# Reciprocals of the softmax sums written by ScalarE to three quadrants, and the end of the last scan block split between GpSimd and VectorE

## The diff under test

In attention, ScalarE computes Exp(-Ln(sum)) three times, reading partitions 96 to 127 and writing to partitions 0 to 31, 32 to 63 and 64 to 95, behind the exponentials of units 6, 7 and 8 (the copy is behind unit 4, the Ln behind unit 5). The spreading matmul and its constant are gone, and VectorE multiplies by the reciprocals in SBUF. The ring keeps its length: the place "spread" behind unit 8 is gone, and an unused place "rest" stands behind "project" at unit 11, both released by the addition of the heads.

In the last scan block of an image, VectorE does the product with C and the fold of step 7. The second half of the sums goes to another bank (BB), and it is summed step by step: direct terms and steps 4 and 5, then the transpose of the first half, then steps 6 and 7, each behind its own fold. The first half's gate stands behind VectorE's fold.

```diff
-READ_SUMS = (4, 6, 8)
+READ_SUMS = (4, 5, 6, 7, 8)
...
-    behind = {8: ["spread"], 11: ["project"]}
+    behind = {11: ["project", "rest"]}
...
+        def y_bank(half, last):
+
+            return BB if half and last else YB
...
-                def spread_sums(J, bank, free):
-                    pe.wait_ge(s_rcp, J + 1)
-                    pe.wait_ge(s_red, free)
-                    nc.tensor.matmul(ps[0:96, bank, :], w("spread")[96:128, 0:96], rcp[96:128, :],
-                                     start=True, stop=True).then_inc(s_bc, 1)
...
-                    if u == 8 and not first:
-                        spread_sums(J - 1, *in_ring(b, j, "spread", real))
...
-                spread_sums(b * NJ + NJ - 1, RB3[0], tail + 1)
-                out_project(b * NJ + NJ - 1, RB3[1], tail + 2)
+                out_project(b * NJ + NJ - 1, RB3[0], tail + 1)
...
-                def direct(S, par, half):
+                def direct(S, par, half, last=False):
 
                     M = M0 + S
-                    pe.wait_ge(s_gate, 3 + 2 * M + half)
+                    bank = y_bank(half, last)
+                    if bank == YB:
+                        pe.wait_ge(s_gate, 3 + 2 * M + half)
+                    else:
+                        pe.wait_ge(s_dbx, START + M * 14 + 14)
...
+                def sum_last(S, par, t):
+
+                    M = M0 + S
+                    if t < L - 1:
+                        pe.wait_ge(s_fold, 7 * M + t)
+                    else:
+                        pe.wait_ge(s_fold7, b + 1)
+                    of = H[:, slot(t, par), :].rearrange("p (q n e) -> p q n e", q=RB, n=ST_N)
+                    to = ps[:, y_bank(1, True), 128 * (t % 4):128 * (t % 4) + 128].rearrange("p (q e) -> p q e", q=RB)
+                    for n in range(FOLDED):
+                        mm = nc.tensor.matmul(to, w("ident"), of[:, :, n, :], start=False,
+                                              stop=(t == L - 1 and n == FOLDED - 1))
+                    if t == L - 1:
+                        mm.then_inc(s_sum, 1)
...
-                direct(NM - 1, 1, 1)
+                direct(NM - 1, 1, 1, True)
+                for t in (4, 5):
+                    sum_last(NM - 1, 1, t)
                 turn_y(NM - 1, 0, False)
-                sum_4567(NM - 1, 1, 0, FOLDED)
+                for t in (6, 7):
+                    sum_last(NM - 1, 1, t)
                 turn_y(NM - 1, 1, False)
...
-                    elif u == 3:
+                    else:
                         act.wait_ge(s_lns, J + 1)
-                        nc.scalar.activation(rcp[96:128, :], lns[96:128, :], ACT.Exp, scale=-1.0).then_inc(s_rcp, 1)
+                        to = 32 * (u - 3)
+                        nc.scalar.activation(rcp[to:to + 32, :], lns[96:128, :], ACT.Exp, scale=-1.0).then_inc(s_rcp, 1)
...
-                def scale_sums(J, bank):
-                    dve.wait_ge(s_bc, J + 1)
-                    nc.vector.tensor_tensor(onrm[:, :], osb[0:96, :], ps[0:96, bank, :],
-                                            ALU.mult).then_inc(s_on, 1)
-                    dve.wait_ge(s_on, START + J + 1)
-                    dve.sem_inc(s_red, 1)
+                def scale_sums(J):
+                    dve.wait_ge(s_rcp, 3 * J + 3)
+                    nc.vector.tensor_tensor(onrm[:, :], osb[0:96, :], rcp[:, :], ALU.mult).then_inc(s_on, 1)
...
+                def times_c_last(S, par, pair):
+                    dve.wait_ge(s_mul, START + (M0 + S) * 14 + 2 * (L - 2) + pair + 1)
+                    of = rows_n_e(states(L - 1, par, pair))
+                    nc.vector.tensor_tensor(of, of, over_e(csb[:, par, :], L - 1, pair), ALU.mult).then_inc(s_hc7, 1)
+
+                def fold_last(par):
+
+                    dve.wait_ge(s_hc7, 2 * b + 2)
+                    half = H[:, slot(L - 1, par), :].rearrange("p (q k x) -> p q k x", q=RB, k=2)
+                    nc.vector.tensor_tensor(half[:, :, 0, :], half[:, :, 0, :], half[:, :, 1, :], ALU.add).then_inc(s_fold7, 1)
...
                 mblocks(dve, scan_block)
+                for pair in range(2):
+                    times_c_last(NM - 1, 1, pair)
+                fold_last(1)
                 gate(NM - 1, 1, 0)
-                gate(NM - 1, 1, 1)
+                gate(NM - 1, 1, 1, True)
...
-                    for t in STEPS:
+                    for t in STEPS[:-1] if last else STEPS:
...
+                    if last:
+                        pool.wait_ge(s_fold7, b + 1)
+                        pool.wait_ge(s_fold, 7 * (M0 + S) + 6)
+                        pool.sem_inc(s_hc, 2)
+                        pool.sem_inc(s_fold, 1)
```

More of the change, by code:

```diff
@@ L88, in ring_real @@
 def ring_real(first, has_next, has_max):
-    there = {"turn": has_next, "none": has_next, "spread": not first, "project": not first}
+    there = {"turn": has_next, "none": has_next, "project": not first, "rest": not first}
     return [there[what] if isinstance(what, str) else has_max for what in RING]
@@ L114 @@
         "conv_b", "gn_w", "gn_b", "conv1d_b", "dt_b"]
-WIDTHS = {"mean": 128, "ident": 128, "ones": 32, "wq": 128, "wk": 128, "wv": 128, "proj": 512, "spread": 128, "head_bias": 4,
+WIDTHS = {"mean": 128, "ident": 128, "ones": 32, "wq": 128, "wk": 128, "wv": 128, "proj": 512, "head_bias": 4,
           "w1": 256, "w2": 256, "vecs": len(VECS), "conv": 9 * 128, "xi": 256, "z": 256, "dt": 128, "bc": 128,
@@ L164, in build @@
         acc = take([ACCS, 1024])
-        osb, lns, rcp = take([TC]), take([TC]), take([TC])
+        osb, lns, rcp = take([TC]), take([TC]), take([TC])[0:96, :]
         onrm = take([TC])[0:96, :]
@@ L219, in build @@
         s_st, s_p32, s_pair, s_acc, s_pv, s_oev = sems("st p32 pair acc pv oev")
-        s_lns, s_rcp, s_bc, s_on, s_pcur, s_proj = sems("lns rcp bc on pcur proj")
+        s_lns, s_rcp, s_on, s_pcur, s_proj = sems("lns rcp on pcur proj")
         s_fc1, s_gelu, s_fc2, s_x2 = sems("fc1 gelu fc2 x2")
@@ L231, in build @@
         s_prod, s_cb, s_ucb, s_gate = sems("prod cb ucb gate")
+        s_hc7, s_fold7 = sems("hc7 fold7")
         s_gmm, s_gmu, s_gsq, s_gvv, s_gln, s_grs, s_gsc2, s_gsc, s_gxp, s_fin = sems("gmm gmu gsq gvv gln grs gsc2 gsc gxp fin")
@@ L691, in direct @@
                     for t in range(4):
-                        nc.tensor.matmul(ps[:, YB, 128 * t:128 * t + 128],
+                        nc.tensor.matmul(ps[:, bank, 128 * t:128 * t + 128],
                                          xcT[:, par, TC * half + 128 * t:TC * half + 128 * t + 128], w("D"),
@@ L695, in direct @@
                     at = 384 if half else 0
-                    nc.tensor.matmul(ps[:, YB, at:at + 128], w("ident"), ucb[:, par, 128 * half:128 * half + 128],
+                    nc.tensor.matmul(ps[:, bank, at:at + 128], w("ident"), ucb[:, par, 128 * half:128 * half + 128],
                                      start=False, stop=False)
@@ L904, in _ @@
                 qchunks(act, attend)
-                for u in range(1, 4):
+                for u in range(1, len(READ_SUMS) + 1):
                     read_sums(b * NJ + NJ - 1, u)
@@ L1135, in max_rows, with add_heads @@
                     dve.sem_inc(s_red, 2)
-                def scale_sums(J, bank):
-                    dve.wait_ge(s_bc, J + 1)
-                    nc.vector.tensor_tensor(onrm[:, :], osb[0:96, :], ps[0:96, bank, :],
-                                            ALU.mult).then_inc(s_on, 1)
-                    dve.wait_ge(s_on, START + J + 1)
-                    dve.sem_inc(s_red, 1)
-                def add_heads(j, J, bank):
+                def scale_sums(J):
+                    dve.wait_ge(s_rcp, 3 * J + 3)
+                    nc.vector.tensor_tensor(onrm[:, :], osb[0:96, :], rcp[:, :], ALU.mult).then_inc(s_on, 1)
+                def add_heads(j, J, bank, released):
                     dve.wait_ge(s_proj, START + J + 1)
@@ L1148, in add_heads @@
                     nc.vector.scalar_tensor_tensor(out=xs, in0=ps[:, bank, :], scalar=w("head_bias")[:, ds(j // NCH, 1)], in1=xs,
-                                                   op0=ALU.add, op1=ALU.add).then_inc(s_red, 1)
+                                                   op0=ALU.add, op1=ALU.add).then_inc(s_red, released)
                 def not_used(j, real):
@@ L1177, in attend @@
                         if u == 8 and not first:
-                            scale_sums(J - 1, bank("spread"))
+                            scale_sums(J - 1)
                         if u == 11 and not first:
-                            add_heads(j - 1, J - 1, bank("project"))
+                            add_heads(j - 1, J - 1, bank("project"), 2)
                     if first or not has_max:
@@ L1183, in _ @@
                 qchunks(dve, attend)
[L1184 to L1187, removed]
+                scale_sums(b * NJ + NJ - 1)
+                add_heads(NJ - 1, b * NJ + NJ - 1, RB3[0], 3)
                 L2 = L0 + NCH
@@ L1261, in dots, with gate @@
```

(7 more changed lines are left out.)

## What the kernel has to compute

```python
# layer 0, per image: n = 64*64 = 4096 positions, 4 heads of 32 channels
scores = einsum('bhdn,bhdm->bhnm', q, k) * scale
attn = softmax(scores, axis=-1)
out = einsum('bhnm,bhdm->bhdn', attn, v)
x = x + einsum('bchw,oc->bohw', out, proj_w) + proj_b
...                                  # layer norm, MLP, residual
# layer 1
y = conv3x3(x) + conv_b
seq = y.reshape(B * H * W, 8, 16)    # 8 steps of 16 features
...                                  # in_proj, conv1d, silu, dt = softplus(...)
dA = exp(dt[..., None] * A)
dBx = dt[..., None] * Bm[:, :, None, :] * xc[..., None]
def step(h, inp):                    # 8 steps, state 32 x 16
    a, b, c = inp
    h = a * h + b
    return (h, sum(h * c[:, None, :], axis=-1))
ym = (ys + D * xc) * silu(z)
out = einsum('nld,ed->nle', ym, out_proj_w)
...                                  # group norm, silu, residual
```

## Where the time went without the edit

| what | us |
|---|---|
| median of 3 runs | 6269.59 |
| lowest, highest | 6264.61, 6281.25 |
| the profiled execution, device time | 6289.48 |
| the profiled execution, span | 6287.7 |

### One profiled run, no edit

The page is one execution under the profiler, slowest core; times in us unless marked ns, Lnnn a source line. Parts: engine busy times, 40 slices in busy tenths (PEclk is TensorE's granted clock), DMA queues, the critical chain, the costliest instruction groups (busy, mean ns, idle before and its releaser), DMA issues. The chain is left out here.

```text
span 6287.7 us, 108245 instructions
## 1 busy us (share of the span) xinstructions
PE 5677.9 (90%) x30160; PEld 2177.8 (35%) x30160; DVE 4583.1 (73%) x6368; ACT 3486.5 (55%) x3958; POOL 4906.2 (78%) x2409
## 2 busy tenths in 40 slices
PE   7999998787799999888779999988978999998886
PEld 2222222455222222245422222234542222222554
DVE  6777772886677777288667777728866777772886
ACT  4666665453466666545346666654534666665453
POOL 5888884788488888478848888847884888884887
PEclk9999999898899999989889999998988999999897
DMA  3000000000300000000030000000002000000000
GB/s 69 0 0 0 0 0 1 1 0 0 68 0 0 0 0 0 1 1 0 0 68 0 0 0 0 0 1 1 0 4 64 0 0 0 0 0 1 1 0 14
DMA packets 34769, 46.82 MB, mean 7 GB/s; under 512 B 5664, under 2 KB 30368, under 8 KB 34464
## 3 DMA queue, kind: packets, MB, share of 16 engines
q1 hardware_dynamic: 34592, 44.53, 3.1%
HBM read 10.70 MB, written 8.39 MB: 3 GB/s over the span
## 5 line engine op out<-in xcount | busy, mean ns | idle before, releaser
L1116 DVE TENSOR_REDUCE arena<-ps 128x1 f32<-128x512 f32 x3840 | 2496.8, 688 | 652.4 <-PE ps L441 650.3
L884 ACT ACTIVATE arena<-ps 128x1024 f32<-128x1024 f32 x2048 | 2094.8, 1024 | 1337.6 <-PE ps L451 1305.4
L1345 POOL TENSOR_TENSOR arena<-arena 128x1024 f32<-128x1024 f32 x640 | 1507.4, 2355 | 478.4 <-ACT arena L884 241.0
L1349 POOL TENSOR_TENSOR arena<-arena 128x1024 f32<-128x1024 f32 x640 | 1509.7, 2359 | 50.2
L466 PE MATMUL ps<-arena 128*32 128x512 f32 x8192 | 1490.7, 606 | 31.1 <-POOL arena L1349 30.6
L469 PE MATMUL ps<-arena,cst 128*32 128x512 f32 x2816 | 1473.0, 606 | 0.0
L441 PE MATMUL ps<-arena 96*128 (+1 forms) x3840 | 1386.3, 384 | 21.2 <-DVEq L1135 18.7
L451 PE MATMUL ps<-arena 98*128 (+1 forms) x4096 | 1232.7, 383 | 5.4 <-DMA arena<-arena 3.5
L1387 POOL TENSOR_TENSOR arena<-arena 128x1024 f32<-128x1024 f32 x448 | 848.1, 1915 | 220.2 <-DVE ps L1242 213.5
L441 PEld LDWEIGHTS ps<-arena 96*128 (+1 forms) x3840 | 369.8, 96 | 1458.7 <-issue 585.1
L985 ACT ACTIVATE ps<-ps 128x1024 f32<-128x1024 f32 x448 | 431.2, 1006 | 686.6 <-PE ps L679 686.3
(11 more groups left out here) (125 smaller groups left out, 4838.5 us busy)
## 6 DMA issues: line engine op xcount, KB each, us to landing
arena<-arena SPq DMA_DIRECT2D x192, 128.0 KB, 3.6
x<-x_in SPq DMA_DIRECT2D x16, 512.0 KB, 7.8
out<-arena SPq DMA_DIRECT2D x16, 512.0 KB, 7.0
arena<-arena SPq DMA_DIRECT2D x256, 1.0 KB
cst<-consts_in SPq DMA_DIRECT2D x1, 2064.5 KB, 7.6
arena<-raw_in SPq DMA_DIRECT2D x1, 192.0 KB, 7.7
```

What stands on the lines that cost most here:

```text
L884: nc.scalar.activation(p32[:, u % NB, :], src, ACT.Exp, scale=SCALE).then_inc(s_p32, 1)
L1116: nc.vector.tensor_reduce(mx[:, m:m + 1], ps[:, bank, :], AX.X, ALU.max).then_inc(s_red, 1)
L1345: nc.gpsimd.tensor_tensor(acc[:, g % ACCS, :], p32[:, u % NB, :], p32[:, (u + 1) % NB, :], ALU.add).then_inc(s_pair, 1)
L1349: nc.gpsimd.tensor_tensor(acc[:, g % ACCS, :], acc[:, g % ACCS, :], p32[:, (u + 2) % NB, :], ALU.add).then_inc(s_acc, 1)
```

## A guess before measuring

TensorE was taken to bound the attention passes, and GpSimd's chain the last scan block's end. From 6269.6 us, 118 for attention and 22 for the scan ends came off, giving 6130 us, range 6095 to 6190.

## Timing with the edit

Faster: a run takes 2.5% less time than it did.

| | before | after |
|---|---|---|
| median, us | 6275.4 | 6113.9 |
| lowest to highest, us | 6264.6 to 6283.1 | 6112.5 to 6120.5 |
| profiled execution, span | 6287.7 | 6110.9 |

The ratio is 0.9746, with a 95% interval of 0.9727 to 0.9764; the medians lie 161.5 us apart.

What follows compares the result with a forecast made beforehand.

Steps and rivals of the forecast that it cites:

- The main cause: Attention passes: TensorE, 99.5% busy, sets the pace; removing the matmul that spreads the reciprocals gives up 1.03 to 1.09 us each.
- The loss of 0.08 us per pass: Attention passes: GpSimd, going from 88% to about 91%, may hold TensorE; 0.95 us net counted for 124 passes, 118 us.
- the named way to a slower kernel: Attention: delayed exponentials hold up scores, 2 x 0.63 us per pass, 160 us added against 140 saved, about 6290; slower 0.03.
- The end of the last scan block: Each image's last scan block: sums end at about 6260 instead of 6265.4, TensorE becoming the chain; 5.4 us per image, 22 in all.
- The mis-sized term: Last scan block's end: TensorE's sums of steps 6 and 7, after the transpose, take about 4.5 us, to about 6260.
- The wrong step: Last scan block: the chain runs through GpSimd; with VectorE doing step 7, GpSimd is done some 6 us sooner.

## Afterwards

### Why the prediction was right in direction and mechanism, and where its terms were off

The forecast was 140 us less; the medians fell by 161.5 us, from 6275.4 to 6113.9.

**The main cause: TensorE sets the pace in attention, and the spreading matmul took 1.03 us of it in every pass. Right.** The prediction argued that TensorE is 99.5% busy there at full clock, so that whatever leaves it shortens the pass, and put the saving at 1.03 to 1.09 us before any loss. From output projection to output projection a pass went from 28.44 to 27.41 us, 1.03 us less, and the attention part of the change alone, with the scan as before, took 137.5 us off the kernel (124 such passes make 128 of them). With a matmul of the same shape put back into the changed kernel, its result read by nobody, the pass was 28.50 us and the kernel 6243.0 us (6277.0 for the kernel before beside it). So the time was TensorE's own, and not a wait around the matmul.

**The loss of 0.08 us per pass that was taken off. Didn't happen.** The prediction took 0.95 us net, since GpSimd would go from 88% to about 91% busy and might hold TensorE at times. GpSimd did go to 91.9%, and it didn't matter: each pass kept the full 1.03 us. Over 124 passes that is 128 us instead of 118.

**ScalarE's extra operations, the named way to a slower kernel. Rightly judged to be free.** They take 0.62 us each and fell into ScalarE's idle time in front of its exponentials, which went from 180 to 148 us in 500 us. With two more of them in each pass the pass stayed at 27.41 us.

**The end of the last scan block. Right in kind, too small in size, and one of its two causes was wrong.** The prediction had TensorE become the chain, the work that sets the end, with the sums of steps 4 and 5 done before those of steps 6 and 7, and 5.4 us saved per image. From the last multiplication of the recurrence to the end of the sums the fourth image went from 20.35 to 13.05 us, and over the four images 26.8 us were saved instead of 22. The mis-sized term is the sum of two steps: the estimate of about 4.5 us was taken from a stretch at a granted clock of 0.80, and it was 3.74 us at 1.00. The wrong step is that GpSimd being done sooner helps. It was to be done some 6 us sooner; its last fold ended 7.0 us after the multiplication instead of 11.3, so 4.3 us sooner, and VectorE's fold of step 7 ended after 8.1 us. With GpSimd doing step 7 again and the sums still taken step by step into the other bank, the stretch took 13.4 us and the kernel 6115.5 us, ratio 0.9747 against 0.9746. With VectorE's share kept and the sums taken together as before, it took 20.4 us in two images and 18.9 in the two others, and the ratio was 0.9782, that of the attention part alone. So nearly all of the gain here is from summing the steps as their folds are done, for which the change uses a bank of its own: in the kernel before, the sums of four steps stood behind step 7's fold, with 8.97 us. A part of the 7.3 us is the clock, as in the two images with 18.9 us the same sums took 7.07 us. VectorE's share is worth 0.4 us per image.

**What the prediction didn't have: the granted clock in the scans.** Stretches in which no line changed took 24 us less in the profiled execution of the changed kernel than in that of the kernel before. One block of the scan, as windows (from:to, length, busy time of TensorE, weight loads, VectorE, ScalarE and GpSimd, then the clock as a share of full speed). First the kernel before, first image:

```profile
1221.33:1277.72 56.39, 50.50 (x292) 33.09 (x292) 47.64 (x46) 27.48 (x35) 49.86 (x26) 0.85 0.00 1
```

The changed kernel, first and second image:

```profile
1188.97:1241.43 52.46, 44.71 (x309) 30.27 (x308) 47.45 (x45) 27.39 (x35) 48.06 (x25) 1.00 0.00 1
2707.61:2763.92 56.31, 50.43 (x294) 33.08 (x293) 47.63 (x45) 27.48 (x35) 49.97 (x26) 0.85 0.00 1
```

The last two are the same code in one execution. At a mean of 1.00 (2.4 GHz throughout) the block takes 52.5 us; at 0.85 (part of it at 1.2 GHz) it takes 56.3. In the trace of the kernel before, this block took 56.3 to 56.4 us at 0.85 in all four images. An image's scan took 487.9 to 488.6 us there, and 472.6 to 480.4 in the changed kernel. With the attention part of the change alone, whose scans have no changed instruction, all four images took 479.6 or 479.7 us. So this part doesn't need the scan's change. Nor does it come reliably: in the changed kernel's own second and fourth image this block stood at 56.3 us, and with the matmul put back into attention in two images of four.

How much of it is due to the change isn't shown. One kernel's own executions differ by as much: the kernel before took from 6264.6 to 6290.8 us in its executions (6268.4 us at a mean granted clock of 0.945, 6290.8 at 0.939), and the profiled one, with 6289.5 us at 0.940, is among the slowest. Of the 161.5 us between the medians, 128 and 27 are accounted for, and some 7 are left; the interval of the ratio reaches from 148 to 171 us, so these 7 are within the noise. In the scans TensorE waits for VectorE between its bursts, up to 5.8 us at a time in the kernel before; whether the changed timing makes the fast level likelier, and what decides it for one block, stays open.

The Trainium skill, page "TensorE: Matmul & The Clock Gate", section "HAM oscillation — how this bites in real kernels", describes TensorE falling back to its half clock because of the gaps between its bursts, and paying for it once per burst. The trace of the kernel before agrees in kind: from 200 to 900 us, in attention, TensorE was 99% busy and the clock stayed at 1.00, and from 1100 to 1500 us, in the scan, it was 73% to 90% busy in windows of 100 us and the clock's mean was 0.81 to 0.93.

### What to carry to other kernels

Where one engine is over 99% busy at full clock, price a small operation on it by the distance from its start to the start of the next operation of that engine, and expect all of it back; check the receiving engine for idle time in front of its own regular work. When two measures at once shorten a chain's end, ask of each what the chain would be without it: here the consumer's 9 us of sums were the chain, starting them before the last input was ready was nearly the whole gain, and having the last input sooner was worth 0.4 us of 6.7 per image. Where the clock isn't steady, compare the parts of the trace that the change touches, as the total also carries what the clock did in the others.

### What the runs showed of the hardware

**VectorE and GpSimd take turns when VectorE reads two operands from SBUF.** The end of the last scan block in the changed kernel, one instruction per row (lines 1416 and 1422 are GpSimd's products and fold of step 6, lines 1281 and 1287 VectorE's of step 7):

```profile
6074.53 1.92 POOL L1416 TENSOR_TENSOR arena<-arena 128x1024 f32<-128x1024 f32 x1 [1.64 <-DVE arena L1257]
6075.50 2.03 DVE L1281 TENSOR_TENSOR arena<-arena 128x1024 f32<-128x1024 f32 x1
6076.41 2.90 POOL L1416 TENSOR_TENSOR arena<-arena 128x1024 f32<-128x1024 f32 x1
6077.45 2.93 DVE L1281 TENSOR_TENSOR arena<-arena 128x1024 f32<-128x1024 f32 x1
6079.38 3.22 POOL L1422 TENSOR_TENSOR arena<-arena 128x1024 f32<-128x1024 f32 x1
6080.42 3.27 DVE L1287 TENSOR_TENSOR arena<-arena 128x1024 f32<-128x1024 f32 x1
```

Each of VectorE's three operations ends 1.08 us after the end of the GpSimd operation that was running when it began (6076.45, 6079.30 and 6082.60), however long its own row is. GpSimd's second product and its fold end 1.77 and 2.22 us after the VectorE operation in front of them. It is so in all four images, to about 0.01 us. That is what turns would give: the rows hold the waiting time too, and the work itself is about as long as without company (1.21 to 1.23 us for VectorE on 128x1024 elements with one operand in PSUM, about 1.9 and 2.36 us for GpSimd's product and fold in the kernel before). Together they needed 9.2 us for the work of steps 6 and 7 (6074.5 to 6083.7), and GpSimd alone took 12.4 us for it in the kernel before (6244.0 to 6256.4).

In attention it shows too. VectorE's multiplication of 96x512 took 683 ns with one operand in PSUM. With both in SBUF it took 686 to 689 ns in the four cases in which GpSimd ran nothing beside it, and a median of 789 ns over all. Of GpSimd's 640 second additions, all at 2.36 us before, 124 now took 2.69 us: exactly the 124 that ran beside this multiplication. In all 124 the multiplication ended 0.54 to 0.55 us after the addition that was running when it began; in the four in which it began early in that addition, it took 2.52 us. It cost nothing there, as TensorE was the one that counted.

The Trainium skill, page "GPSIMD Engine Reference", section "Specifications", says that GpSimd shares its SBUF interfaces with VectorE, and names VectorE instructions with two SBUF inputs as a case of contention. The trace agrees: GpSimd's times were steady (2.36 us) as long as VectorE's second operand came from PSUM.
